# Normalisation and softmax division from VectorE to Pool, with a new order of expert stages, exponents and scores

**Trace summary.** How to read it: one execution, slowest core, us unless ns; L and a number is a source line. 1 busy time by engine, 2 the same in 40 slices (tenths; PEclk the granted TensorE clock), 3 DMA queues, 4 the chain that set the end, 5 groups by cost and what they waited for, 6 DMA issues and landing times.

```text
span 1904.1 us, 44343 instructions
## 1 busy us (share of the span) xinstructions
PE 1852.5 (97%) x16816; PEld 885.6 (47%) x16816; DVE 1566.8 (82%) x3083; ACT 1432.9 (75%) x2840; POOL 883.0 (46%) x1210
## 2 busy tenths in 40 slices
PE   6999999999999999999999999999999999999997
PEld 3444444444444444444444444444444444444446
DVE  4988998888888888988889888988888888788826
ACT  3388887777777777777788787778877877777782
POOL 6142333455655567555643434435334454544520
PEclk8599998999999999999999999999999999999999
DMA  7111110000100101001100101001100010000000
GB/s 254 35 68 68 58 42 3 1 28 27 52 2 35 35 24 47 2 35 35 35 35 2 51 25 62 2 2 52 40 19 8 2 30 29 24 2 8 7 2 12
DMA packets 39380, 61.91 MB, mean 33 GB/s; under 512 B 5632, under 2 KB 20608, under 8 KB 39040
## 3 DMA queue, kind: packets, MB, share of 16 engines
q1 hardware_dynamic: 39168, 59.08, 9.5%
HBM read 30.74 MB, written 27.26 MB: 30 GB/s over the span
## 4 chain that ended last, share of the span: by engine, by line
PE 86%; DVE 9%; ACT 2%; issue 2%; POOL 1%; DMA 0%; DVEq 0%; ACTq 0%; POOLq 0%
PE ps_sum L1212 28%; PE ps_banks L1178 20%; PE ps_banks L1232 11%; PE ps_banks L1153 9%; PE ps_banks L1253 8%; DVE negmax L940 5%; PE ps_banks L1124 2%; PE ps_banks L1167 2%; PE ps_banks L1131 1%; DVE xn L958 1%; PE ps_banks L1110 1%; PE ps_banks L1223 1%; ACT sums L810 1%; PE ps_banks L1138 1%; PE ps_banks L1160 1%
## 5 line engine op out<-in xcount | busy, mean ns | idle before, releaser
L940 DVE TENSOR_REDUCE negmax<-ps_banks 128x1 f32<-128x512 f32 x2048 | 1280.7, 680 | 196.0 <-PE ps_banks L1153 192.4
L803 ACT ACTIVATE probs<-ps_banks 128x512 f32<-128x512 f32 x2048 | 1085.7, 604 | 195.2 <-PE ps_banks L1178 182.5
L1153 PE MATMUL ps_banks<-kx,qx 24*128 24x512 f32 x2048 | 650.0, 507 | 7.4 <-DVE hid L991 3.6
L1178 PE MATMUL ps_banks<-qx,kx 26*128 26x512 f32 x2048 | 528.6, 500 | 3.5 <-DVE hid L991 1.8
L1212 PE MATMUL ps_sum<-probs,vg 128*9 128x256 f32 (+1 forms) x6144 | 463.8, 374 | 6.8 <-ACT sums L810 6.0
L1178 PEld LDWEIGHTS ps_banks<-qx,kx 26*128 26x128 f32 x2048 | 197.3, 183 | 374.1 <-issue 168.1
L692 POOL TENSOR_SCALAR scaled<-scaled,gates 128x128 f32<-128x128 f32 x516 | 182.9, 372 | 283.1 <-ACT scaled L854 244.2
L1153 PEld LDWEIGHTS ps_banks<-kx,qx 24*128 24x128 f32 x2048 | 260.4, 185 | 103.6 <-ACT probs L803 55.1
L664 POOL TENSOR_TENSOR pdiag<-probs,causal 128x512 f32<-128x512 f32 x128 | 163.5, 1278 | 173.3 <-ACT probs L803 172.4
L680 POOL TENSOR_TENSOR hid<-hid,first 128x512 f32<-128x512 f32 x129 | 164.9, 1278 | 125.8 <-DVE hid L991 121.4
L1212 PE MATMUL ps_sum<-probs,w 128*9 128x256 f32 (+1 forms) x2560 | 187.7, 365 | 2.0 <-ACT sums L810 1.3
(11 more groups left out here) (104 smaller groups left out, 1289.0 us busy)
## 6 DMA issues: line engine op xcount, KB each, us to landing
qk_rows<-limbs SPq DMA_DIRECT2D x36, 512.0 KB, 3.5
qx<-qk_rows SPq DMA_DIRECT2D x128, 96.0 KB
kx<-qk_rows SPq DMA_DIRECT2D x128, 96.0 KB
qx<-mlimbs SPq DMA_DIRECT2D x512, 2.0 KB
qk_rows<-prod_c SPq DMA_DIRECT2D x8, 512.0 KB, 3.7
qk_rows<-prod_s SPq DMA_DIRECT2D x4, 512.0 KB, 2.7
out_dram<-x SPq DMA_DIRECT2D x8, 256.0 KB, 2.3
x<-in_x SPq DMA_DIRECT2D x3, 512.0 KB, 5.9
```

The lines of the kernel that those rows point to most:

```text
L803: act.activation(m.probs[:, blk % PROB_SLOTS, EXP_HEADS[k], :], bank, ACT.Exp, scale=SCALE).then_inc(s.freed[SCALAR], 1)
L940: dve.tensor_reduce(m.negmax[:, unit // UNITS % 2, half, col:col + 1], bank, AX.X, ALU.max, negate=True).then_inc(s.freed[VECTOR], 1)
L1153: pe.matmul(bank_of(("scores", unit, k)), m.qx[rows, n % SLOTS, tile * P:(tile + 1) * P], m.kx[rows, n % SLOTS, half * CHUNK:(half + 1) * ...
L1178: pe.matmul(bank, m.kx[rows, n % SLOTS, j * P:(j + 1) * P], m.qx[rows, n % SLOTS, half * CHUNK:(half + 1) * CHUNK], start=True, stop=True) ...
```

**Starting point.**

| | before |
|---|---|
| median of three runs | 1905.57 us (1901.0 to 1913.17) |
| profiled execution, its span | 1906.13 us, 1904.1 us |
| TensorE busy | 1852.5 us (97%) |
| VectorE busy | 1566.8 us (82%), of it 1280.7 in 2048 score maxima of 680 ns |
| ScalarE busy | 1432.9 us (75%), of it 1085.7 in 2048 exponents of 604 ns |
| Pool busy | 883.0 us (46%) |
| chain that ended last | PE 86%, DVE 9%, ACT 2%, issue 2%, POOL 1% |
| TensorE's visible waits: turn (L1110) for xn of VectorE | 16.9 us in 3 waits |
| mix matmul (L1253) for VectorE, for Pool | 3.9 us, 1.6 us |

**Computes.**

```python
x = x + attn_a(layernorm(x))   # softmax over all keys, then the causal mask on the probabilities
x = x + ffn(layernorm(x))      # router softmax, top 2 of 8 experts, and one shared expert
x = x + attn_b(layernorm(x))   # rotary q and k, softmax, output projection and bias
x = x + ffn(layernorm(x))      # an expert: (silu(x @ w1) * (x @ w3)) @ w2
```

**Change tried.** Pool, not VectorE, normalises x (`apply`) and divides the softmax sums (`finish`); VectorE keeps the reciprocal, and the copy of the mean is gone, in place of which Pool negates it. In an expert the second hidden matmul comes one step behind the first instead of three, Pool's product two instead of four, the mix eleven instead of seven, the gate thirteen instead of nine. A step's matmuls go exponent, score, exponent, score. LEAD goes from 30 to 26. Offsets of the items that depend on these move by one to three steps. Reads of a bank are counted by the reader's own order (`freed`).

```diff
-LEAD = 30
+LEAD = 26
-X_SLOTS = 3
+X_SLOTS, HIDDEN_AFTER = 3, 1
+H3_AT, Y_AT, GATE_AT = 1, 11, 13
...
 def prepared(layer, c, at):
-    return staged(at, (0, ("stats", layer, c)), (1, ("moments", layer, c)), (5, ("apply", layer, c)),
+    return staged(at, (0, ("stats", layer, c)), (1, ("moments", layer, c)), (3, ("apply", layer, c)),
                   (8, ("turn", layer, c)), (11, ("logits", layer, c)))
...
 def feed_forward(k, at):
-    return staged(at, (0, ("h1", k)), (3, ("h3", k)), (4, ("hidden", k)), (7, ("y", k)), (9, ("gate", k)))
+    return staged(at, (0, ("h1", k)), (H3_AT, ("h3", k)), (H3_AT, ("product", k)), (H3_AT + HIDDEN_AFTER, ("hidden", k)),
+                  (Y_AT, ("y", k)), (GATE_AT, ("gate", k)))
...
-        add_side(side, {(p + 1) * UNITS + 2 * WEIGH_LAG + 3: [("sums", p)]})
+        add_side(side, staged((p + 1) * UNITS + 2 * WEIGH_LAG + 3, (0, ("sums", p)), (2, ("finish", p))))
...
+        both = scores_of(step + LEAD) if step + LEAD < TOTAL else []
         for k in range(2):
             items.append(("exp", blk, part * 2 + k))
-            whole = blk + 1 - WEIGH_LAG
-            if part and not k and whole > 0 and whole % NT == 0:
-                items.append(("copy", whole // NT - 1))
-        if step + LEAD < TOTAL:
-            items += scores_of(step + LEAD)
+            items += both[k:k + 1]
+        items += both[2:]
...
             items.append(("weigh", blk - WEIGH_LAG, part))
+            if part and (blk + 1 - WEIGH_LAG) % NT == 0:
+                items.append(("copy", (blk + 1 - WEIGH_LAG) // NT - 1))
...
     def deviations(layer, c):
...
+        pool.tensor_scalar(m.lower[:, i % 2, :], m.mv[:, i % 2, :, 0], -1.0, 0.0, ALU.mult, ALU.add
+                           ).then_inc(s.shifted, 1)
...
+    def apply(layer, c):
+        n, i = counts.nth("apply", layer, c), counts.nth("stats", layer, c)
+        pool.wait_ge(s.rstd_done, i + 1)
+        if n >= 2:
+            turned = [item for item in counts.turns if item[0] == "turn"][n - 2]
+            pool.wait_ge(s.filled[SCALAR], counts.use(*turned) + 1)
+        for t in range(CT):
+            tile = c * CT + t
+            last = pool.tensor_scalar(m.xn[:, n % 2, t * P:(t + 1) * P], m.x[:, tile_cols(tile)],
+                                      m.lower[:, i % 2, t:t + 1], m.rstd[:, tile:tile + 1], ALU.add, ALU.mult)
+        last.then_inc(s.xn_done, 1)
...
+    def finish(p):
...
+        pool.wait_ge(s.inverted, p + 1)
+        pool.tensor_tensor(dst, src[:, :, :, 0:HD], m.recip[:, turn, :, :].to_broadcast([P, CT, GH, HD]), ALU.mult
+                           ).then_inc(s.finished, 1)
+        if masked_after(n):
+            cols = m.x[:, chunk_cols(c)].rearrange("p (t d) -> p t d", t=CT)[:, :, g * GR:(g + 1) * GR]
+            pool.wait_ge(s.finished, p + 1)
+            pool.tensor_tensor(cols, cols, dst.rearrange("p t h d -> p t (h d)"), ALU.add).then_inc(s.headed, 1)
...
-        dve.tensor_copy(m.mean[:, c * CT:(c + 1) * CT], m.mv[:, i % 2, :, 0]).then_inc(s.stats_kept, 1)
...
-    def apply(layer, c):
...
-    def finish(p):
+    def invert(p):
...
         dve.reciprocal(m.recip[:, turn, :, :], src[:, :, :, HD:HD + 1]).then_inc(s.inverted, 1)
```

More of the change, by code:

```diff
@@ L130, in projected_a @@
 def projected_a(c, at):
-    return staged(at, (0, ("stats", 0, c)), (1, ("moments", 0, c)), (4, ("apply", 0, c)), (6, ("turn", 0, c)),
+    return staged(at, (0, ("stats", 0, c)), (1, ("moments", 0, c)), (3, ("apply", 0, c)), (6, ("turn", 0, c)),
                   (7, ("q", 0, c)), (9, ("k", 0, c)), (9, ("low", 0, c)), (9, ("store", 0, c)), (11, ("v", 0, c)))
 def projected_b(c, at):
-    return staged(at, (0, ("stats", 2, c)), (1, ("moments", 2, c)), (5, ("apply", 2, c)), (8, ("turn", 2, c)),
+    return staged(at, (0, ("stats", 2, c)), (1, ("moments", 2, c)), (3, ("apply", 2, c)), (8, ("turn", 2, c)),
                   *((10 + 2 * use + i, ("qk", 2, c, use, i)) for use in range(2) for i in range(2)),
@@ L181, in woven @@
     for b in range(B):
-        more, at = routed(1, b * HALVES, HALVES, (b + 1) * HALVES * of_chunk + 11)
+        more, at = routed(1, b * HALVES, HALVES, (b + 1) * HALVES * of_chunk + 13)
         add_side(side, more)
@@ L185, in woven @@
     for c in range(CHUNKS - 1):
-        at = (CHUNKS + c + 1) * of_chunk + 9
+        at = (CHUNKS + c + 1) * of_chunk + 12
         add_side(side, mixed_heads(c, at))
@@ L196, in woven @@
             free = max(free, at)
-            if free + 9 >= TOTAL:
+            if free + GATE_AT >= TOTAL:
                 break
@@ L266, in ended @@
     items = [("weigh", blk, part) for blk in range(last - WEIGH_LAG, last) for part in range(2)]
-    items += [("copy", p), ("sums", p)]
+    items += [("copy", p), ("sums", p), ("finish", p)]
     units = list(range(done, 2 * LAYER_UNITS))
@@ L275, in ended @@
         add_side(side, {1 + i * (late - 1) // len(stages): stage})
-    items += [("h1", done), ("h3", done)]
+    items += [("h1", done), ("h3", done), ("product", done)]
     for i, k in enumerate(units):
@@ L279, in ended @@
         if i + 1 < len(units):
-            items += [("h1", k + 1), ("h3", k + 1)]
+            items += [("h1", k + 1), ("h3", k + 1), ("product", k + 1)]
         items.append(("mix", k))
@@ L322, in __init__ @@
                 chained += 1
+        self.read = {SCALAR: {}, VECTOR: {}}
+        for item in plan:
+            held = ("h3", *item[1:]) if item[0] == "product" else item
+            if held[0] in READER and item[0] != "h3":
+                read = self.read[READER[held[0]]]
+                read[held] = len(read)
         added = [("y" if item[0] == "gate" else "omix", *item[1:]) for item in plan if item[0] in ("gate", "oadd")]
@@ L332, in use, with freed @@
         return self.uses[READER[item[0]]][item]
+    def freed(self, *item):
+        return self.read[READER[item[0]]][item]
     def bank(self, *item):
@@ L381, in allocate @@
     m.shifted = sb("shifted", [P, 2, CT])
-    m.mean = sb("mean", [P, TILES])
+    m.lower = sb("lower", [P, 2, CT])
     m.rstd = sb("rstd", [P, TILES])
@@ L437, in signals @@
     s.cleared, s.constants, s.w_high, s.w_split = (sem(k) for k in ("cleared", "constants", "w_high", "w_split"))
-    s.moments, s.stats_done, s.stats_kept, s.shifted, s.rstd_done, s.xn_done = (
-        sem(k) for k in ("moments", "stats_done", "stats_kept", "shifted", "rstd_done", "xn_done"))
+    s.moments, s.stats_done, s.shifted, s.rstd_done, s.xn_done = (
+        sem(k) for k in ("moments", "stats_done", "shifted", "rstd_done", "xn_done"))
     s.filled = {SCALAR: sem("filled_scalar"), VECTOR: sem("filled_vector")}
@@ L447, in signals @@
         sem(k) for k in ("masked", "weighed", "acc_copied", "acc_cleared"))
-    s.inverted, s.headed = (sem(k) for k in ("inverted", "headed"))
+    s.inverted, s.finished, s.headed = (sem(k) for k in ("inverted", "finished", "headed"))
     s.hidden, s.added, s.mixed = (sem(k) for k in ("hidden", "added", "mixed"))
-    s.finished, s.weighted = sem("finished"), sem("weighted")
+    s.weighted = sem("weighted")
     s.biased = sem("biased")
@@ L616, in deviations @@
         i = counts.nth("stats", layer, c)
-        pool.wait_ge(s.stats_kept, i + 1)
+        pool.wait_ge(s.stats_done, (i + 1) * CT)
         if i >= 2:
@@ L621, in deviations @@
                            ).then_inc(s.shifted, 1)
-        pool.wait_ge(s.shifted, i + 1)
+        pool.tensor_scalar(m.lower[:, i % 2, :], m.mv[:, i % 2, :, 0], -1.0, 0.0, ALU.mult, ALU.add
+                           ).then_inc(s.shifted, 1)
+        pool.wait_ge(s.shifted, 2 * (i + 1))
         pool.tensor_tensor(m.rstd[:, c * CT:(c + 1) * CT], m.shifted[:, i % 2, :], m.expo[:, :], ALU.pow
                            ).then_inc(s.rstd_done, 1)
+    def apply(layer, c):
[9 more added lines that the diff above has]
+        last.then_inc(s.xn_done, 1)
     def low_of_x(layer, c):
@@ L629, in low_of_x @@
         t = counts.turns[("turn", layer, c)]
-        pool.wait_ge(s.freed[SCALAR], counts.use("turn", layer, c) + 1)
+        pool.wait_ge(s.freed[SCALAR], counts.freed("turn", layer, c) + 1)
         pool.tensor_tensor(m.x_lo[:, slot, :], m.xt[:, t % 2, :], m.x_hi[:, slot, :].bitcast(F32),
@@ L643, in low_limb @@
         if layer == 0:
-            pool.wait_ge(s.freed[SCALAR], counts.use("k", layer, c) + 1)
+            pool.wait_ge(s.freed[SCALAR], counts.freed("k", layer, c) + 1)
         source = m.prod_c[:, :] if layer else whole_qk(m, c)
@@ L648, in split_max @@
     def split_max(p):
-        pool.wait_ge(s.freed[SCALAR], counts.use("maxima", p) + 1)
+        pool.wait_ge(s.freed[SCALAR], counts.freed("maxima", p) + 1)
         if p:
@@ L658, in mask @@
         d = counts.nth("mask", blk)
-        pool.wait_ge(s.freed[SCALAR], counts.use("exp", blk, GH - 1) + 1)
+        pool.wait_ge(s.freed[SCALAR], counts.freed("exp", blk, GH - 1) + 1)
         if d >= 2:
@@ L665, in mask @@
```

(72 more changed lines are left out.)

**Effect.** The edit saved 4.5% of the run time.

The changed kernel takes 1820.72 us, median of four runs (1818.92 to 1824.83), beside 1905.95 us of the kernel before: a ratio of 0.955 (95% interval 0.952 to 0.958), 85 us less where 39 were forecast. Ratios are taken over fast runs alone; of all the runs told here one was slow, the 1914.2 us of a later experiment.

What follows compares the result with a forecast made beforehand. Three nearly balanced engines, coupled by seven banks, were taken to lose time to whichever is late. From 1906 us it took 26 (VectorE's work), 10 (alternating) and 3 (later mix), lead about zero: 1867 us, 1820 to 1905 in 8 of 10 cases.

Steps and rivals of the forecast that it cites:

- What bounds the kernel: Whole kernel: TensorE (some 1600 us real work), VectorE (1567) and ScalarE (1433), coupled by seven banks, lose time to whichever is late.
- The expert's offsets: In the experts: the later mix removes few waits that show, about 3 us gained.
- The work taken off VectorE: VectorE's queue: 79.8 us of work leaves it, 25 to 40% counted as gained, 20 to 32 us, say 26.
- Alternating exponents and scores: A step's four attention matmuls: a score can go ahead of an exponent that waits, 10 us gained.
- The shorter lead (26 steps instead of 30) and the tail: Prologue saves eight maxima (5 us), given back by scores in late steps and one more expert in the tail: about zero.
- The slow case: Span maxima with seven steps instead of eleven: 1.5 us wait at each of 63 spans, about 1960 us; slower by over 1%: 0.09.

Runs made afterwards that it cites:

- a later experiment: Changed kernel with only the normalisation and the division of the softmax sums back on VectorE: 1888.78 us (1881.26 to 1914.2, eight runs), ratio 0.990.

**Why the prediction was wrong: right in direction, less than half in size.**

The prediction was 1867 us, 39 less than before; 1820.7 were measured, 85 less. That this still lies within its range of 1820 to 1905 us, by 0.7 us, is owed to the width of the range.

**Main cause, as far as the runs go.** Two parts of the change make the gain together: the expert's new offsets, and the normalisation and softmax division moved from VectorE to Pool. With only the expert's offsets put back to the old ones (second hidden matmul three steps behind the first, mix seven) the kernel took 1888.5 us, 0.990 of the time before; with only the normalisation and the division put back on VectorE it took 1888.8 us, again 0.990. The whole change gives 0.955. So without either of the two, everything else is worth 1%, and with both it is worth 4.5%. Inside the offsets the larger share is the second hidden matmul one step behind the first instead of three: with that alone put back the kernel took 1867.3 us, 45 us more than the changed kernel by the ratios (34 to 57); with only the mix put back to seven steps 1837.4 us, 12 us more.

**What bounds the kernel: held.** The prediction said that three engines with nearly equal work, coupled by seven banks, lose time to whichever is late, and that part of TensorE's 97% is hidden waiting. After the change the same matmuls show 1744.5 us busy instead of 1852.5, and at most some 17 us of that difference can be the clock.

**The expert's offsets, sized at 3 us: the step that failed.** The prediction looked only at the later mix, went by the few waits that show in front of the mix matmul (3.9 us for VectorE, 1.6 us for Pool), and did not price the earlier second hidden matmul at all. Putting the offsets back cost 66 us, 45 of them with the second hidden matmul alone. That cost does not show at the moved matmuls; it shows as idle time of the engines that read TensorE's results. With the second hidden matmul late, ScalarE waited 163.7 us for exponent matmuls instead of 113.6, VectorE 257.3 us for scores instead of 195.6. These waits locate the loss and do not price it: with only the mix early VectorE waited 252.3 us, and the kernel lost 12 us. A reading that fits: behind the first hidden matmul ScalarE has 1.2 us of extra work (a tanh and a copy of some 0.6 us each), behind the second VectorE has 0.69 us. Three steps apart the two delays come one after the other, and the engines wait for each other twice; one step apart they overlap. By an estimate the overlap could save at most the shorter of them, 0.69 us for each of 128 experts, 88 us; 45 us were measured. That the delays overlap is argued from the sizes and the waits, and no run shows it; that the distance of the second hidden matmul counts is shown.

**The work taken off VectorE, sized at 26 us: also too small.** The prediction counted a third of the 79.8 us. With the normalisation and the division put back on VectorE it was busy 1578.7 us instead of 1497.4, 81 us more, and 67 us came back, more than four fifths. That holds only in the new order: with the expert's old offsets this relief, the alternation, the later reciprocal and the shorter lead were worth 1.0% together, some 19 us. So on the kernel as it was 26 us may even have been too much (the relief was never run alone on it), and the mistake was to add terms that depend on each other. Taken one by one, offsets (66), VectorE's work (67), matmul order (11) and reciprocal (21) would be 165 us, twice the 85 of the whole. Why each of the two needs the other was not isolated. Two rows bear on it. With the work back on VectorE, TensorE waited 25.6 us for score maxima instead of 7.9, so there VectorE's queue is what is late. With the old offsets it waited 11.0 us at the mix for Pool's product, 1.6 before: the old offsets leave the product three steps, and Pool has more to do now. As waiting that shows, that is 9 of the 66 us; the rest stays open.

**Left out of the sum: the reciprocal two steps later.** Before, VectorE stood 62.4 us in 49 waits at the reciprocal of the softmax sums for ScalarE's copy of them. The diff moves the reciprocal two steps on, and the prediction passed over it. With the reciprocal and the division back in the old step the kernel took 1843.9 us, 21 us more.

**Alternating exponents and scores, sized at 10 us: held.** With the old order (two exponents, then two scores) the kernel took 1834.1 us, 11 us more, uncertain by 8. On the four matmuls of a step the Trainium skill, "TensorEngine Tiling (Array Packing)", section Tiling Modes, says that different tiles of the array can run their matmuls in parallel. The traces agree: where nothing holds them, four matmuls of 24 or 26 rows start within 0.02 us of each other and hold the chain 0.43 us, in either order (at 600.19 us of the changed kernel, at 603.52 us with the old order); two steps further on in the changed kernel, at 602.41 us, the last of the four starts 0.17 us late. So the order should matter only where one of the four waits for a bank; that is argued.

**The shorter lead (26 steps instead of 30) and the tail, sized at zero: held by the trace, not run alone.** The first span's sums are copied at 106.0 us, 106.3 before. What fits is that the normalisation on Pool takes back what the shorter lead saves (eight maxima of 0.68 us, 5 us): TensorE's waits for it are 23.4 us in three, 16.9 before on VectorE. The tail is 2.7 us longer.

**The slow case, a span's row maxima too late for its first exponent at the shorter lead: did not happen.** The prediction gave it 1.5 us for each of 63 spans; TensorE waited 0.6 us in three waits for the DMA that brings them.

**The clock took a part.** TensorE's mean granted clock rose from 0.976 to 0.984. Share withheld times span is 46 us before and 29 us after, so at most some 17 us of the gain are the clock. The same working for the profiled runs with one part put back: with the normalisation and division back on VectorE it is 64 us (clock 0.966), so up to 35 of that part's 67 us; with the second hidden matmul late 33 us (clock 0.982), so up to 4 of the 43 us by which that run is longer. In that run the loss from the distance of the two hidden matmuls is thus nearly all waiting at full clock, while up to half of what VectorE's work costs may be the clock that falls behind its late maxima. For the matmul order, the mix and the reciprocal, each put back alone, the clock could be more than half of the profiled difference (9 of 17, 15 of 20 and 21 of 28 us).

**What to carry to other kernels.**

Where engines with nearly equal load are coupled by a short ring of buffers, the distance between side items that load different readers is worth a run: one step instead of three between an expert's two hidden matmuls gave 45 us here. Why is argued only (two delays that overlap). An item that waits for a neighbour's copy belongs a step or two behind it. Do not price such a move by the waits at the moved instruction, and do not take the waits of the starved engines for the price either: 62 and 57 us more of VectorE's waiting went with 45 and 12 us of time. Do not add up parts that depend on each other: here, without either of two parts, all the rest was worth 1%.

**What the runs showed of the hardware.**

A late maximum can cost more than its wait. In the run with the normalisation and division back on VectorE, TensorE stood 1.35 us for a score maximum in a stretch where it worked 8.11 of 10 us. The granted clock was 0.50 from 294 to 302 us, which is 1.2 GHz, and the same weighting took 1.04 us instead of 0.62, four exponents and scores 0.79 us instead of 0.49. The Trainium skill, "TensorE: Matmul & The Clock Gate", Part 1, has two rates, 1.2 and 2.4 GHz; the trace agrees, with 1.00 before the stop and 0.50 behind it. Between 100 and 1760 us of that run TensorE shows 18 stops of 0.8 us or more for VectorE, and behind 12 of them the granted clock, taken over the next 12 us, was 0.57 to 0.86; behind the other six it stayed at 1.00. A stop that shows is not needed: in the kernel before, the clock was 0.50 from 290 to 300 us while TensorE was drawn busy for 9.95 of 10 us. In the changed kernel the granted clock stayed at 1.00 from 120 to 1720 us. Seven runs of the kernel with VectorE's work back had clocks of 0.966 to 0.953 and spans of 1879.5 to 1902.0 us: 25.5 us more of withheld clock went with 22.5 us more of time.

The move to Pool was cheap: a division of 128 x 128 took Pool 0.41 us. On VectorE it took 0.38 or 0.51 us before, depending on the target's layout, and 0.49 or 0.57 us put back into the changed kernel. A normalised tile took Pool 0.45 us, VectorE 0.41 before and 0.46 put back. At 128 x 512 with two inputs Pool took 1.28 us, where VectorE's multiply in the rotary step took 0.69.
